# A fused recurrence, mixer and gated-MLP kernel: tiles of ScalarE, GpSimd and VectorE work reordered inside a unit, and the opening's statistics moved to another PSUM bank

**Profiler page.** The page is one execution under the profiler, slowest core; times in us unless marked ns, Lnnn a source line. Parts: engine busy times, 40 slices in busy tenths (PEclk is TensorE's granted clock), DMA queues, the critical chain, the costliest instruction groups (busy, mean ns, idle before and its releaser), DMA issues.

```text
span 2285.9 us, 29962 instructions
## 1 busy us (share of the span) xinstructions
PE 2179.0 (95%) x10036; PEld 1811.3 (79%) x10036; DVE 1777.8 (78%) x2860; ACT 1186.9 (52%) x1979; POOL 1081.9 (47%) x1043
## 2 busy tenths in 40 slices
PE   6688999999999999999999999999999999999998
PEld 3468878888888888888788888878888887888888
DVE  7688887878878787787878778787877878797623
ACT  5645555555544555554555555455555545555434
POOL 3822443455445445544544455444545544453433
PEclk9789999999999999999999999999999999999999
DMA  9734544343434434344443434344343444433435
GB/s 310 237 99 136 147 133 118 107 133 102 142 114 132 125 106 133 103 141 115 133 124 107 132 106 138 115 133 124 110 128 109 135 115 132 124 106 116 139 120 144
DMA packets 479852, 298.42 MB, mean 131 GB/s; under 512 B 71120, under 2 KB 472656, under 8 KB 479696
## 3 DMA queue, kind: packets, MB, share of 16 engines
q1 hardware_dynamic: 474992, 284.59, 42.8%
q10 hardware_dynamic: 4704, 11.87, 1.5%
HBM read 273.07 MB, written 23.07 MB: 130 GB/s over the span
## 4 chain that ended last, share of the span: by engine, by line
PE 73%; DVE 14%; POOL 6%; issue 3%; ACT 3%; DMA 0%; SPq 0%; ACTq 0%; DVEq 0%; POOLq 0%
PE wide L1842 42%; PE bank L1842 31%; POOL G L753 3%; DVE gt L1635 2%; POOL H L753 1%; DVE G L1639 1%; DVE t L1462 1%; DVE e L1452 1%; DVE xn L1483 1%; DVE xn L1480 1%; POOL kk L723 1%; POOL hs L745 1%; ACT xpc L1040 1%; DVE t L1467 1%; POOL hs L764 1%
## 5 line engine op out<-in xcount | busy, mean ns | idle before, releaser
L753 POOL TENSOR_TENSOR G<-gt,G 128x512 fp32r<-128x512 f32 (+1 forms) x272 | 380.4, 1401 | 457.3 <-ACT gt L1084 375.6
L1842 PE MATMUL wide<-H,ring 128*128 128x512 f32 (+1 forms) x2176 | 534.3, 394 | 24.9 <-ACT H L1081 24.9
L1842 PE MATMUL wide<-G,ring 128*128 128x512 f32 (+1 forms) x2176 | 523.6, 391 | 0.1
L1842 PEld LDWEIGHTS wide<-H,ring 128*128 128x128 f32 x2176 | 395.0, 189 | 105.9 <-ACT H L1081 31.2
L1842 PEld LDWEIGHTS wide<-G,ring 128*128 128x128 f32 x2176 | 392.1, 188 | 74.4 <-DVE gt L1635 0.3
L753 POOL TENSOR_TENSOR H<-gt,H 128x512 fp32r<-128x512 f32 (+1 forms) x136 | 190.9, 1422 | 248.5 <-ACT gt L1084 248.5
L1842 PE MATMUL wide<-hx,ring 128*128 128x512 f32 (+1 forms) x1088 | 261.1, 392 | 4.0 <-issue 2.7
L1842 PE MATMUL bank<-kk,wcs 128*128 128x256 f32 x1024 | 242.0, 379 | 2.1 <-DVE kk L1594 2.1
L1842 PE MATMUL bank<-xn,wcs 128*128 128x256 f32 x1024 | 241.7, 379 | 0.4 <-DMA wcs<-w_cs 0.4
L1842 PEld LDWEIGHTS wide<-hx,ring 128*128 128x128 f32 x1088 | 196.0, 189 | 48.5 <-issue 2.9
L915 ACT ACT_TABLE_LOAD x170 | 218.1, 1283 | 3.0
(11 more groups left out here) (263 smaller groups left out, 3461.4 us busy)
## 6 DMA issues: line engine op xcount, KB each, us to landing
ring<-wlo SPq DMA_DIRECT2D x680, 256.0 KB, 3.2
wcs<-w_cs SPq DMA_DIRECT2D x256, 256.0 KB, 4.3
wlo<-st_hi SPq DMA_DIRECT2D x20, 512.0 KB, 7.8
cin<-c_in SPq DMA_DIRECT2D x64, 128.0 KB, 3.6
st<-h ACTq DMA_DIRECT2D x16, 512.0 KB, 6.0
out<-hres SPq DMA_DIRECT2D x32, 256.0 KB, 3.5
tpq<-tg SPq DMA_DIRECT2D x4, 896.0 KB, 6.7
pq<-tpq SPq DMA_DIRECT2D x62, 52.0 KB, 2.6
```

Source lines behind the costliest of these rows:

```text
L753: eng.tensor_tensor(split_to(u, i, 1), gt[:, i % 2, 0:width(u)], split_to(u, i, 0), ALU.subtract).then_inc(*c_pool.step(f"l{i}"))
L1842: return eng.matmul(out_, w, x, start=start, stop=stop, **kws)
```

**Timings so far.**

- time, median of 3: 2288.27 us (2287.6 to 2289.46)
- profiled execution's own time: 2287.67 us
- its span in the profile: 2285.9 us
- granted TensorE clock, mean: 0.984
- PE busy: 2179.0 us, 95%
- DVE busy: 1777.8 us, 78%
- ACT busy: 1186.9 us, 52%
- POOL busy: 1081.9 us, 47%

**Reference program.**

```python
h = s4_token_mix(x)                        # diagonal state space over T=256: 32 batches, 256 channels
# d1: post-norm twice
h = layernorm(h + rwkv_block(h))
h = layernorm(h + ffn(h))

def rwkv_block(x):                         # "A" makes x1, "B" makes the channel mix
    kvr = (layernorm(x) * g1 + b1) @ W_tm  # 256 -> 3 x 256, then k, v, r mixed with x of the step before
    y = wkv(time_decay, time_first, k, v)  # log-sum-exp recurrence over time
    x = x + sigmoid(r) * y
    kk = (layernorm(x) * g2 + b2) @ W_cm   # 256 -> 1024, mixed with x of the step before
    rr = sigmoid(xn * cmr + xp * (1 - cmr))
    return x + rr * (square(relu(kk)) @ W_cp)

def ffn(x):                                # "C": 256 -> 1024 -> 1024 -> 1024 -> 256
    h = silu(lin(x, w1)) * lin(x, w2)
    h = gelu(lin(h, h1))
    h = gelu(lin(h, h2))
    return lin(h, w3)
```

**Patch.** Nothing is computed otherwise; orders change. (1) ScalarE, second half of a unit: the gelu of the last H tile (`gelu(1, 7)`) and B's copies of the step before (`b_prev`) go ahead of A's square. First half: `gelu(1, 5)` goes ahead of B's third square. (2) GpSimd: low part 13 goes between B's third sum and sum of squares, and low part 14 moves from the end of the first half to the second half, behind B's sums. (3) VectorE, first half: `c1` of the next chunk's V, a product, moves from ahead of A's norm to behind D's output. (4) Opening: the statistics of A's chunk 1 go to bank S_G (as those of later chunks do), no longer to S_ST, ahead of B's; the wait conditions follow. The last difference of the weight check, the last scan and a part of V(2) change place.

```diff
--- before.py
+++ after.py
@@ -880,7 +880,9 @@
                     d_sum(d, d % 2)
                 if B:
                     b_sum_sq(b, b % 2)
-                if j == 0:
+                if j == 1:
+                    lows(14)
+                else:
                     lows(0)
                 if A:
                     a_sum_sq(a, a % 2)
@@ -900,8 +902,12 @@
                 lows(*((10, 11, 12) if j == 0 else (20, 21)))
                 if B:
                     b_sum3(b, b % 2)
+                if j == 0:
+                    lows(13)
+                if B:
                     b_sum_sq3(b, b % 2)
-                lows(*((13, 14) if j == 0 else (22, 23)))
+                if j == 1:
+                    lows(22, 23)
 
             opening()
             low_weights()
@@ -927,14 +933,14 @@
                 b = wide[:, PIECE * (i % 2):PIECE * (i % 2) + PIECE]
                 eng.activation(b, b, ACT.Abs, accum_out=flag[:, i:i + 1]).then_inc(w_nz, 1)
 
-            def piece(i):
+            def piece(i, scan=True):
                 if i + RING - 2 < NPIECE:
                     load_piece(i + RING - 2)
                 eng.wait_ge(ld_p[i % RING], 16 * (i // RING + 1))
                 if i not in (12, 13) and highs(i):
                     eng.wait_ge(put_h[i % RING], 16 * highs(i))
                 eng.activation(rounded(i), st[:, i % RING], ACT.Copy).then_inc(w_hi, 1)
-                if i >= 1:
+                if i >= 1 and scan:
                     any_low(i - 1)
 
             def o_x():
@@ -995,7 +1001,7 @@
 
             def a_rstd(n, p):
                 after(eng, a_pe, "var", n)
-                rstd(a_act, "lnv", "rstd", n, rs1, S_ST if n < 2 else S_G)
+                rstd(a_act, "lnv", "rstd", n, rs1, S_ST if n < 1 else S_G)
 
             def a_decay(n, p):
                 after(eng, a_vec, "d11", n)
@@ -1119,14 +1125,16 @@
                     b_sq(b, bp)
                 if j == 0:
                     silu(1)
+                else:
+                    gelu(1, 7)
+                    if b is not None:
+                        b_prev(b, bp)
                 if a is not None:
                     a_sq(a, ap)
-                if b is not None:
-                    b_prev(b, bp)
                 if j == 0:
+                    if b is not None:
+                        b_prev(b, bp)
                     silu(2)
-                else:
-                    gelu(1, 7)
                 if d is not None:
                     d_sq(d, dp)
                 if j == 0:
@@ -1165,13 +1173,13 @@
                     tables(GELU)
                     a_tanh_y(a, ap)
                 if j == 0:
-                    gelu(1, 2, 3, 4)
+                    gelu(1, 2, 3, 4, 5)
                 else:
                     gelu(2, 4, 5, 6)
                 if b is not None:
                     b_sq3(b, bp)
                 if j == 0:
-                    gelu(1, 5, 6)
+                    gelu(1, 6)
                 else:
                     gelu(2, 7)
                     if b is not None:
@@ -1208,14 +1216,15 @@
                 a_log_sum(0, 0)
                 piece(19)
                 piece(20)
+                piece(21, False)
                 a_factors(0, 0)
                 tables(GELU)
                 a_tanh_y(0, 0)
                 a_x(1, 1)
-                piece(21)
+                any_low(20)
+                a_sq(1, 1)
                 b_sq(0, 0)
                 b_prev(0, 0)
-                a_sq(1, 1)
                 tables(LN_EXP)
                 b_rstd(0, 0)
                 a_rstd(1, 1)
@@ -1471,12 +1480,12 @@
                 after(eng, a_pe, "mean", n)
                 after(eng, a_pe, "kvr2", n - 1)
                 x = cur(xw[:, p]).rearrange("p (c b) t -> p c b t", c=CT)
-                m = win1(bank[S_ST if n < 2 else S_G][:, 0:TOK]).unsqueeze(1).broadcast_to([P, CT, NB, NT])
+                m = win1(bank[S_ST if n < 1 else S_G][:, 0:TOK]).unsqueeze(1).broadcast_to([P, CT, NB, NT])
                 eng.tensor_tensor(xn[:].rearrange("p c (b t) -> p c b t", t=NT), x, m, ALU.subtract).then_inc(*a_vec.step("xc"))
 
             def a_norm(n, p):
                 after(eng, a_act, "rstd", n)
-                newton(a_vec, n, rs1, hs1, stat=S_ST if n < 2 else S_G)
+                newton(a_vec, n, rs1, hs1, stat=S_ST if n < 1 else S_G)
                 eng.scalar_tensor_tensor(xn[:], xn[:], -0.5, both(rs1), ALU.mult, ALU.mult).then_inc(*a_vec.step("xn"))
                 after(eng, a_vec, "xn", n)
                 for h in range(CT):
@@ -1704,8 +1713,8 @@
                 wkv_out(0, 0)
                 wkv_val(0, 0)
                 wkv_res(0, 0)
+                a_center(1, 1)
                 b_center(0, 0)
-                a_center(1, 1)
                 b_norm(0, 0)
                 a_norm(1, 1)
                 b_relu(0, 0)
@@ -1718,14 +1727,14 @@
                 wkv_sum(1, 1)
                 gather_flag()
                 g_v(2, 0)
+                g_v(2, 1)
+                b_res(0, 0)
                 wkv_bb(1, 1)
-                b_res(0, 0)
                 set_flag()
+                b_center3(0, 0)
                 wkv_new(1, 1)
-                b_center3(0, 0)
                 wkv_aa(1, 1)
                 wkv_gap(1, 1)
-                g_v(2, 1)
                 b_newton3(0, 0)
                 b_result(0, 0)
                 wkv_out(1, 1)
@@ -1777,9 +1786,7 @@
                 if j == 0:
                     v("a1")
                 gates(7)
-                if j == 0:
-                    v("c1")
-                else:
+                if j == 1:
                     v("a1", "c1", "s1")
                 if A and j == 0:
                     a_norm(a, ap)
@@ -1788,7 +1795,7 @@
                 if D:
                     d_out(d, dp)
                 if j == 0:
-                    v("s1")
+                    v("c1", "s1")
                 if A and j == 1:
                     a_norm(a, ap)
                 if prev is not None:
@@ -1922,8 +1929,6 @@
                 else:
                     after(eng, b_act, "sq", n)
                     xs = [sqB[:, 0], sqB[:, 1]]
-                if n == 0:
-                    after(eng, a_vec, "xc", 1)
                 stat(S_ST, 1, *xs).then_inc(*b_pe.step("var"))
 
             def a_mean(n, p):
@@ -1934,10 +1939,11 @@
                     after(eng, a_act, "x", n)
                     xs = halves(xw[:, p])
                 if n == 1:
-                    after(eng, b_vec, "xc", 0)
+                    after(eng, a_vec, "v1", 0)
+                    after(eng, o_vec, "r", 0)
                 if n >= 2:
                     after(eng, b_vec, "k7", n - 2)
-                stat(S_ST if n < 2 else S_G, 0, *xs).then_inc(*a_pe.step("mean"))
+                stat(S_ST if n < 1 else S_G, 0, *xs).then_inc(*a_pe.step("mean"))
 
             def a_var(n, p):
                 if n >= A_SUM:
@@ -1946,9 +1952,7 @@
                 else:
                     after(eng, a_act, "sq", n)
                     xs = [sq1[:, 0], sq1[:, 1]]
-                if n == 1:
-                    after(eng, b_vec, "nv", 0)
-                stat(S_ST if n < 2 else S_G, 1, *xs).then_inc(*a_pe.step("var"))
+                stat(S_ST if n < 1 else S_G, 1, *xs).then_inc(*a_pe.step("var"))
 
             def d_mean(n, p):
                 if n < D_SUM:
@@ -2297,11 +2301,11 @@
                 difference(19)
                 a_tok(1, 1)
                 difference(20)
+                difference(21)
+                a_mean(1, 1)
                 b_mean(0, 0)
-                a_mean(1, 1)
                 b_var(0, 0)
                 a_var(1, 1)
-                difference(21)
                 b_cm(0, 0)
                 for j in (1, 2, 0):
                     a_kvr(1, 1, j)
@@ -2315,8 +2319,8 @@
                 eng.wait_ge(w_nz, NPIECE + 2)
                 mm(bank[0][:, 0:1], mean_w[:], flag[:, NPIECE:NPIECE + 1], True, True).then_inc(fl_sum, 1)
                 b_mean3(0, 0)
+                a_tok(2, 0)
                 b_var3(0, 0)
-                a_tok(2, 0)
                 a_tok(2, 1)
 
             def stages_low(u, j):
```

**Estimate beforehand.** TensorE was taken to bound the kernel. From 2288 us, 38 us of recurring waits and 2 us in the opening, 40 us together, gave 2248 us; with 3 us of caution 2251 us, range 2238 to 2273.

**Effect.** Run time went down by 1.5%.

The changed kernel takes 2253.14 us (median of 4; 2251.35 to 2254.96) against 2287.94 us before. The ratio is 0.9847, with a 95% interval of 0.9831 to 0.9863: 34.8 us, or 1.5%, less. The forecast was 2251 us in a range of 2238 to 2273. The profiled execution took 2254.96 us, its span is 2253.2 us and its mean granted clock 0.984, as before.

A forecast was written before the change was run, and what follows sets the result against it.

The forecast's parts named there:

- The main cause: Inside the units: TensorE bounds the kernel and stands for other engines in three recurring waits, together 48.2 us.
- The step that took 80% of the 48.2 us of three waits: Units: of TensorE's waits for H tile (24.9 us), A's input (11.9) and B's sum (11.4), 38 us would go.
- B's sum: TensorE's wait for GpSimd's sum, 11.4 us in 13: low part 14 would no longer stand ahead of it.
- the 3 us added on top as caution: Forecast raised from 2248 to 2251 us, as given-back shares are more often larger than smaller.
- the sum of 2248 us: Whole kernel: 2288 us less 40 us, from the three waits (38 us) and the opening (2 us).
- The H tile: Last H tile, a unit's second half: made first by ScalarE, its wait of 24.9 us in 15 should vanish.
- A's square would come too late for A's variance: Second half: A's square, behind the tile's activations and B's copies (0.89 us per pair), may make A's variance just late.
- VectorE's product: First half: the product's 0.68 us leaves the path to A's norm, where TensorE waits 0.74 us on average.
- The opening: Filling TensorE's single 8.2 us wait for B's first input with A's mean and the last difference may give 2 us.
- The other side: Late A's square and low part 15: some 2 us twice per unit, 60 us lost, about 2300 us; slower 0.05.

**Why the prediction was right, and where it was off.**

**The main cause was right: recurring waits of TensorE inside the units.** TensorE's busy time stayed nearly the same, 2179.0 us before and 2176.6 us after. With only the orders inside the units changed and the old opening kept, the kernel took 2247.38 us against 2287.47 us before, 40 us less, more than the whole change gained (34.8 us). Undoing one order at a time in the changed kernel, the stretch from the first to the last hx matmul grew by 17.7 us for ScalarE's, 15.2 us for GpSimd's and 5.6 us for VectorE's; together that is 38.5 us, against 40.1 us between the kernel with only the new opening and the whole change, which have the same opening. By the medians the three are 16.0, 10.8 and 3.7 us, 30.5 us together, against 37.9 us; these times hold the opening too, whose first 70 us alone differed by up to 4.5 us between traces. So the shares are good to a few us only. One order inside the units, the gelu of tile 5 ahead of B's third square, was not undone alone.

**The step that took 80% of the 48.2 us of three waits, 38 us, came out at some 40 us, but by errors that cancelled.** The waits behind the opening fell from 48.0 us (24.9 for the H tile, 11.7 for A's input, 11.4 for B's sum) to 14.6 us, 33.4 us or 70%. The elapsed time fell by 5 to 7 us more. A stop costs more than its wait: at B's sum the row says 0.87 us, and the stretch around it is 1.14 us longer than without the stop; at the H tile the row says 1.56 us, and from D's mean matmuls to the next ones, across the stop, it is 4.11 us before and 2.28 us after, 1.83 us. With GpSimd's order put back the waits grew by 11.6 us and the stretch of the units by 15.2 us. The total of 2251 us against 2253.14 us is luck in part as well: the opening lost 3 to 6 us where 2 us of gain was put in, and the 3 us added on top as caution, for no wait that was named, took up more than half of the 5 us by which the sum of 2248 us was short.

**The H tile.** It was said that the wait would vanish if ScalarE made the tile first. It did: 24.9 us in 15 waits before, none after, and with ScalarE's order put back 24.8 us in 15. What was given back is not where the prediction looked. It feared that A's square would come too late for A's variance, and even named that as the way to a slower kernel; in the unit looked at the square's sum ended at 998.35 and the variance matmuls, due at 998.79, did not wait. The new waits stand some 12 us later, where A's normalized input is needed: 8.4 us in all, since VectorE's chain of norms now ends last there. In the unit looked at it is not the square's delay that shows. Counted from D's mean matmuls ahead of the H block, TensorE came to its next mean 1.83 us sooner, but VectorE to its first norm, which waits for ScalarE's reciprocal root, only 1.15 us sooner (after 5.93 us rather than 7.08 us), and its norms up to A's input took 11.05 us rather than 10.46 us. TensorE ran ahead of a chain that had been hidden behind its stop. The reordering was worth 16.0 us of measured time (17.7 us in the units' stretch), not 25.

**B's sum.** It was said that with low part 14 moved from ahead of B's sum the wait would go, and it did. With GpSimd's order, low parts 13 and 14, put back the kernel took 2263.94 us, 10.8 us more, and TensorE waited 11.3 us in 13 places again.

**VectorE's product.** The whole 0.68 us was counted as off the path to A's norm. About half of it counted: with the product put back, TensorE's waits grew by 5.5 us, or 0.37 us for each of 15 units. With the product away, VectorE stood 0.47 us for ScalarE's reciprocal root, whose lateness the product had hidden. The chain was read on one engine, not on the engine that it meets.

**The opening was the step that failed in sign.** It was said that filling TensorE's wait of 8.2 us for B's first input with A's mean and the last difference may give 2 us. With only the opening changed the kernel took 2291.02 us against 2287.47 us, 3.2 us slower by the ratio (1.0004 to 1.0024). Counted from A's first product to the end of the trace, the new opening costs 3.2 us with the old orders in the units and 6.1 us with the new ones. The wait was filled, but B's first input comes from a chain on VectorE that no TensorE work shortens: B's first mean began 30.9 us behind A's first product in all eight traces, with the old opening and the new. So filling it gained nothing; only that A's second product began 0.7 us sooner behind B's first mean can be put to the new bank. What was lost shows in three places. First, TensorE ran the products of B and A at a lower clock. The granted clock in the stretch of the opening that holds A's product, in the kernel before (columns: stretch, us, then busy us and count for PE, PEld, DVE, ACT and POOL, granted clock, DMA share, GB/s):

```profile
115.00:120.00 5.00, 5.00 (x10) 2.65 (x9) 4.86 (x8) 3.44 (x9) 4.84 (x8) 0.54 0.00 0
120.00:125.00 5.00, 4.81 (x23) 3.92 (x22) 3.99 (x8) 2.24 (x3) 1.84 (x2) 1.00 0.16 52
125.00:131.00 6.00, 6.00 (x30) 5.28 (x29) 3.75 (x9) 2.43 (x3) 0.00 (x0) 1.00 0.08 20
```

and in the changed kernel:

```profile
120.00:125.00 5.00, 2.77 (x7) 1.77 (x6) 4.86 (x8) 0.00 (x0) 4.12 (x6) 0.50 0.16 52
125.00:131.00 6.00, 6.00 (x19) 4.84 (x18) 1.61 (x5) 0.00 (x0) 0.00 (x0) 0.62 0.00 0
```

Before, the variance of A and the last difference had waited for the shared bank and so ran right up to the products. The low clock fell on them (0.54 from 115 to 120 us, with TensorE busy throughout), and when A's product came the clock was 1.00. After, all of that was done early, TensorE stood for 4.7 us and again 2.2 us, the clock was 0.50 and 0.62, and A's 24 matmuls took 8.3 us rather than 5.45 us, B's eight 3.8 us rather than 1.9 us. From B's first mean to the end of A's product that makes 26.0 us rather than 23.8 us. The levels are 1.2 and 2.4 GHz. The Trainium skill, in "TensorE: Matmul & The Clock Gate", section "What's actually happening", says that the array's clock is gated by how busy it was shortly before; this trace agrees, with 0.50 behind the idle stretches against 1.00 behind work. Moving the difference alone back behind the statistics did not bring the clock back: the kernel took 2252.14 us and A's product still 8.1 us, behind an idle stretch of 4.0 us. So the place of the difference alone is not the cause, and it is only argued, not shown, that the early variance is.

Second, VectorE's `wkv_bb` for A's second chunk now follows a part of V(2) and B's residual (`b_res`), so A's factors on ScalarE come later, and B's third square stands behind them. ScalarE in the changed kernel:

```profile
152.54 0.63 ACT L1018 ACTIVATE e<-e 128x512 f32<-128x512 f32 x1 [7.37 <-DVE e L1534]
...
153.71 1.28 ACT L921 ACT_TABLE_LOAD   x1
155.00 0.91 ACT L1031 ACTIVATE e<-e,halfwu 128x256 f32<-128x256 f32 x2
155.81 0.61 ACT L1062 ACTIVATE kk<-x 128x512 f32<-128x512 f32 x1
156.44 1.28 ACT L921 ACT_TABLE_LOAD   x1
```

Counted from TensorE's first mean of B (105.96, and 103.39 before) the factors begin after 46.6 us rather than 40.9 us, and TensorE's wait for B's third square is 2.62 us rather than 1.44 us. From the third mean to the third variance it is 6.3 us rather than 3.5 us.

Third, the first hx matmul does not show the whole of this. VectorE's hx, which needs that variance, is ready 56.8 us behind B's first mean rather than 52.3 us, 4.5 us later. TensorE's first hx matmul comes only 2.9 us later, since before it stood 1.6 us more behind a ready hx. The rest is lost just behind. B's next input is ready 3.0 us behind hx in both kernels; TensorE now waits 0.91 us for it, where it did not wait before, and takes 11.83 us rather than 9.13 us from the first hx matmul to the block of 32: 2.7 us. With only the opening changed these are 0.92 us and 11.91 us, with only the units changed no wait and 9.13 us, so this is the new opening's doing. Which of its reorderings makes these losses was read from the traces and not undone alone.

**The other side.** A loss of 60 us was given as the strongest way to a slower kernel, at 0.05. Nothing of it came.

**What to carry to other kernels.**

Where one engine is busy 95% and the rest is single recurring waits, the list of its waits is the budget: reordering its suppliers took away 33 us of 48 us of waits here, and was worth some 40 us. Before counting a wait as gone, follow the engines to the next place where they meet and ask what ends there once this wait is away; the product of 0.68 us was worth 0.37 us, and the tile's 25 us were worth 16 us. Filling a wait of the bottleneck engine pays only if the filler would otherwise have stood on the path; that work which kept it running just ahead of a large product may be worth more where it was is argued here, not shown. And before work of one chain is pulled ahead of another's on a shared engine, look at what the other chain feeds next.

**What the runs showed of the hardware.**

A stop of TensorE of 0.87 us in the rows cost 1.14 us of elapsed time, and one of 1.56 us cost 1.83 us, as said above. The first 70 us of the opening differ between the traces of these kernels, though no reordering stands in them: A's first product began between 70.5 us and 75.0 us in the eight traces (72.5 before, 75.0 after, 70.5 with only the opening changed), and B's first mean followed 30.9 us behind it in each. With one trace of each kernel it is not shown whether this differs from run to run or from kernel to kernel. TensorE's clock behind like waits differs too: with the same opening, A's 24 matmuls near 180 us took 8.40 us before, behind a wait of 2.7 us, and 6.84 us with only the units changed, behind one of 2.5 us. A difference of 2 or 3 us between two single traces of such a kernel is therefore read from a marker behind that stretch, not from the span.
